# Attention banked by sequence, with normalisation in smaller pieces, and expert products ahead of the last output product

**Profiler page.** How to read it: one execution, slowest core, us unless ns; L and a number is a source line. 1 busy time by engine, 2 the same in 40 slices (tenths; PEclk the granted TensorE clock), 3 DMA queues, 4 the chain that set the end, 5 groups by cost and what they waited for, 6 DMA issues and landing times.

```text
span 942.4 us, 10472 instructions
## 1 busy us (share of the span) xinstructions
PE 912.6 (97%) x2798; PEld 465.4 (49%) x2798; DVE 670.0 (71%) x1153; ACT 521.5 (55%) x858; POOL 93.9 (10%) x86
## 2 busy tenths in 40 slices
PE   9999999999999999997999999999999999999998
PEld 3566646665566556664444444343443443334443
DVE  3566657667676667766544486899999999756665
ACT  5555455554655455552110143989898989884222
POOL 0000000000000000000000011123332323401000
PEclk9999999999999999999899999999999999999999
DMA  9200000000000002100354520000000000043333
GB/s 353 114 0 1 1 1 3 1 0 1 0 3 0 0 0 59 35 1 1 98 145 140 155 67 23 0 1 0 1 0 1 0 1 0 1 91 69 75 83 91
DMA packets 17502, 38.15 MB, mean 40 GB/s; under 512 B 2416, under 2 KB 2672, under 8 KB 16944
## 3 DMA queue, kind: packets, MB, share of 16 engines
q1 hardware_dynamic: 17456, 37.61, 14.3%
HBM read 36.16 MB, written 1.44 MB: 40 GB/s over the span
## 4 chain that ended last, share of the span: by engine, by line
PE 83%; ACT 7%; issue 4%; DVE 3%; POOL 0%; ACTq 0%; DVEq 0%; POOLq 0%
PE bank L415 11%; PE bank L423 7%; PE bank L436 6%; PE bank L533 6%; PE bank L521 5%; PE bank L668 5%; PE bank L399 4%; PE bank L616 4%; PE bank L794 3%; PE bank L776 3%; PE bank L657 3%; PE bank L425 3%; PE bank L437 3%; PE bank L782 3%; PE bank L407 3%
## 5 line engine op out<-in xcount | busy, mean ns | idle before, releaser
L415 PE MATMUL bank<-stack,wfeat 128*128 128x512 f32 x256 | 133.0, 604 | 3.6 <-ACT stack L963 3.2
L971 ACT ACTIVATE feat<-bank 128x512 f32<-128x512 f32 x128 | 75.9, 593 | 69.6 <-PE bank L415 67.9
L1547 DVE TENSOR_TENSOR scores<-bank,consts 128x384 f32<-128x384 f32 x128 | 71.4, 557 | 46.4 <-PE bank L425 45.7
L980 ACT ACTIVATE hr<-bank,vec 64x512 f32<-64x512 f32 x64 | 43.6, 682 | 97.8 <-PE bank L437 96.9
L423 PE MATMUL bank<-feat 128*128 128x256 f32 x256 | 83.6, 408 | 5.7 <-DVE scores L1547 2.2
L1554 DVE SCALAR_TENSOR_TENSOR hr<-bank,hr 64x512 f32<-64x512 f32 x64 | 44.1, 689 | 57.7 <-ACT hr L986 56.6
L423 PEld LDWEIGHTS bank<-feat 128*128 128x128 f32 x256 | 40.3, 188 | 84.7 <-issue 69.0
L436 PE MATMUL bank<-scores,v_aug 128*128 128x256 f32 x256 | 77.7, 385 | 0.0
L1651 DVE SCALAR_TENSOR_TENSOR hh<-bank,gb 128x512 f32<-128x512 f32 x64 | 44.0, 689 | 46.4 <-PE bank L521 45.4
L657 PE MATMUL bank<-wk,wrwkv 128*128 128x512 f32 x128 | 61.6, 602 | 5.3 <-ACT feat L1140 5.0
L521 PE MATMUL bank<-nrm,wmoe 128*128 128x512 f32 (+1 forms) x128 | 65.9, 601 | 0.0
(11 more groups left out here) (191 smaller groups left out, 1678.5 us busy)
## 6 DMA issues: line engine op xcount, KB each, us to landing
gb<-gates SPq DMA_DIRECT2D x96, 256.0 KB, 4.1
wrwkv<-in_wrwkv_dram SPq DMA_DIRECT2D x1, 3328.0 KB, 19.2
wgu<-in_wgu_dram SPq DMA_DIRECT2D x1, 1088.0 KB, 20.8
x<-in_x_dram SPq DMA_DIRECT2D x4, 256.0 KB, 4.5
wmoe<-in_keys_dram SPq DMA_DIRECT2D x1, 1024.0 KB, 9.9
wmoe<-in_vals_dram SPq DMA_DIRECT2D x1, 1024.0 KB, 11.7
out_dram<-x SPq DMA_DIRECT2D x4, 256.0 KB, 6.3
wdn<-in_wdn_dram SPq DMA_DIRECT2D x1, 576.0 KB, 21.7
```

What stands on the lines that cost most here:

```text
L415: pe.matmul(bank[FEAT[f % 2]][:, :], wfeat[:, h, :], stack[:, s, h, :], start=True, stop=True).then_inc(S["feat_done"], 1)
L971: act.activation(feat[:, p % 2, i // 2, i % 2, :], bank[FEAT[i % 2]][:, :], ACT.Exp).then_inc(S["feat_exp"], 1)
L1547: dve.tensor_tensor(scores[:, i, :], bank[SC][:, 0:3 * P], causal, ALU.mult).then_inc(S["masked"], 1)
```

**Old kernel.**

- time, median of 3 runs: 944.54 us (943.25 to 947.67)
- the profiled execution: 944.19 us, span 942.4 us, mean granted TensorE clock 0.996
- TensorE busy: 912.6 us, 97% of the span
- VectorE busy: 670.0 us, 71%
- ScalarE busy: 521.5 us, 55%
- VectorE copy into `stack` (L1536), 64x512: 64 times, 695 ns each
- VectorE `excess` (L1554), 64x512: 64 times, 689 ns each
- VectorE `scale` (L1560), 64x512: 64 times, 685 ns each
- ScalarE logarithm into `hr` (L980), 64x512: 64 times, 682 ns each
- TensorE idle, 10 to 440 us, by what it waited for: ScalarE `stack` 3.2 us, VectorE `scores` 2.2 us, ScalarE `feat` 1.9 us, VectorE `x` 0.5 us

**Computes.**

```python
def _causal_linear_attention(qp, kp, v):
    def step(carry, qkv):
        S, z = carry
        q_t, k_t, v_t = qkv
        S = S + jnp.einsum('bhd,bhe->bhde', k_t, v_t)
        z = z + k_t
        num = jnp.einsum('bhd,bhde->bhe', q_t, S)
        den = jnp.einsum('bhd,bhd->bh', q_t, z) + EPS
        return ((S, z), num / den[..., None])
    ...
qp = _favor_plus(q, W_feat)
kp = _favor_plus(k, W_feat)
y = _causal_linear_attention(qp, kp, v)
return y @ Wo
...
scores = jax.nn.relu(jnp.einsum('nd,edf->nef', xt, keys))
scores = scores * gate_full[:, :, None]
out = jnp.einsum('nef,efv->nv', scores, values)
```

**Modification.** The two banks of `attend` now hold one sequence each (both heads) in place of one head each (both sequences). ScalarE's logarithms and exponential, and VectorE's `excess` and `scale`, work on 256 columns of one sequence at a time: six ScalarE instructions in place of three for a pair, eight VectorE ones in place of four; `correct` stays whole. All eight now stand at the head of VectorE's iteration, before the copy and the first mask; before, they stood between the copy and the masks. `correct` moves ahead of the third mask. At the end of the last group the first two `hidden` products are put between the two halves of `scale`, and TensorE makes up to four expert products up and two down before the last output product. The experts' sums of the first group go to the bank of the scores, the others to one of the attention banks.

```diff
--- before.py
+++ after.py
@@ -60,10 +60,10 @@
 PER_GROUP = [
     (2 * NT, ["v_done"]),
     (NT, ["v_evac", "v_evac2"]),
-    (NP, ["inv_ready", "scaled", "yt_copied", "wo_done"]),
-    (16, ["inv_logged", "proj_done", "stack_odd", "stack_even", "odd_copied", "av_done",
+    (NP, ["yt_copied", "wo_done"]),
+    (16, ["inv_ready", "scaled", "proj_done", "stack_odd", "stack_even", "odd_copied", "av_done",
          "up_done", "h_done", "down_done"]),
-    (32, ["feat_done", "feat_exp", "score_done", "masked"]),
+    (32, ["inv_logged", "feat_done", "feat_exp", "score_done", "masked"]),
     (C1, ["g_done", "silu_done", "su_done", "h1_done", "down1_done"]),
     (C1 - 1, ["u_done"]),
     (3, ["gate_norm"]),
@@ -428,10 +428,10 @@
                 def attend(p, b):
 
                     pe.wait_ge(S["masked"], 32 * g + 4 * p + 2 * b + 2)
-                    pe.wait_ge(S["scaled"], 8 * g + p)
+                    pe.wait_ge(S["scaled"], 16 * g + max(2 * p + b - 1, 0))
                     for h in range(2):
                         sc = scores[:, 2 * b + h, :]
-                        o = bank[AV[h]][:, b * T:(b + 1) * T]
+                        o = bank[AV[b]][:, h * T:(h + 1) * T]
                         v0, v1 = (v_aug[:, 2 * b + i, p, h:h + 2, :].rearrange("p a e -> p (a e)") for i in range(2))
                         pe.matmul(o, v0, sc[:, 0:T], start=True, stop=False)
                         mm = pe.matmul(o[:, P:T], v1, sc[:, T:T + P], start=False, stop=True)
@@ -521,11 +521,6 @@
                 pe.matmul(bank[b][:, :], keys[:, c * P:(c + 1) * P], group(nrm, g),
                           start=True, stop=True).then_inc(S["up_done"], 1)
 
-            pe.wait_ge(S["feat_exp"], 32 * NG + 32)
-            for c in range(2):
-                up(1, c, 2 + c)
-            project_out(NG, NP - 1)
-
             def down(g, c, b):
                 if c == 0:
                     pe.wait_ge(S["x2_added"], g)
@@ -533,21 +528,26 @@
                 pe.matmul(bank[b][:, :], vals[:, c, :], hh[:, c % 3, :], start=(c == 0),
                           stop=(c == C0 - 1)).then_inc(S["down_done"], 1)
 
+            pe.wait_ge(S["feat_exp"], 32 * NG + 32)
+            pe.wait_ge(S["masked"], 32 * NG + 32)
+
             def experts0(g, first):
                 for c in range(C0 + 2):
-                    if c < C0 and not (first and c < 2):
+                    if c < C0:
                         up(g, c, 2 + c % 2)
                     if c >= 2:
-                        down(g, c - 2, 6)
+                        down(g, c - 2, SC if first else AV[1])
                     if first:
-                        if c == 1:
+                        if c == 3:
+                            project_out(NG, NP - 1)
+                        if c == 4:
                             pe.wait_ge(S["x1_added"], NG + 1)
                             center_group(norm_moe0(NG), group(x, NG), SIDE)
-                        if c == 3:
+                        if c == 6:
                             variance_group(norm_moe0(NG), SIDE0[0], SIDE)
-                        if c == 6:
+                        if c == 9:
                             logits(NG, E0, SIDE)
-                        if c == 12:
+                        if c == 14:
                             turn_gates(NG, E0, SIDE)
                     else:
                         j = g - 1
@@ -971,19 +971,18 @@
                     act.activation(feat[:, p % 2, i // 2, i % 2, :], bank[FEAT[i % 2]][:, :],
                                    ACT.Exp).then_inc(S["feat_exp"], 1)
 
-                def log_sums(p):
-
-                    act.wait_ge(S["av_done"], 16 * g + 2 * p + 2)
-                    act.wait_ge(S["scaled"], 8 * g + p)
+                def invert_sums(p, b):
+
+                    act.wait_ge(S["av_done"], 16 * g + 2 * p + b + 1)
+                    act.wait_ge(S["scaled"], 16 * g + max(2 * p + b - 1, 0))
+                    cols = slice(b * T, (b + 1) * T)
                     for h in range(2):
                         rows, dens = slice(64 * h, 64 * h + 64), slice(64 - 64 * h, 128 - 64 * h)
-                        act.activation(rden[rows, :], bank[AV[h]][dens, :], ACT.Ln, bias=den_eps[dens, :],
-                                       scale=math.exp(-DEN_SHIFT)).then_inc(S["inv_logged"], 1)
-
-                def invert_sums(p):
-
-                    act.wait_ge(S["inv_logged"], 16 * g + 2 * p + 2)
-                    act.activation(rden, rden, ACT.Exp, bias=den_shift, scale=-1.0).then_inc(S["inv_ready"], 1)
+                        act.activation(rden[rows, cols], bank[AV[b]][dens, h * T:(h + 1) * T], ACT.Ln,
+                                       bias=den_eps[dens, :], scale=math.exp(-DEN_SHIFT)).then_inc(S["inv_logged"], 1)
+                    act.wait_ge(S["inv_logged"], 32 * g + 4 * p + 2 * b + 2)
+                    act.activation(rden[:, cols], rden[:, cols], ACT.Exp, bias=den_shift,
+                                   scale=-1.0).then_inc(S["inv_ready"], 1)
 
                 j = g - 1
                 for p in range(NP):
@@ -997,16 +996,16 @@
                     if side and p == 1:
                         gate_exp(j, E0)
                     if p >= 1:
-                        log_sums(p - 1)
-                        invert_sums(p - 1)
+                        invert_sums(p - 1, 0)
+                        invert_sums(p - 1, 1)
                     exps(p, 3)
                     if side and p == 0:
                         rstd_group(norm_moe0(j), SIDE0, OUT)
                 if not final:
                     values(g + 1, 1)
                     values(g + 1, 3)
-                log_sums(NP - 1)
-                invert_sums(NP - 1)
+                invert_sums(NP - 1, 0)
+                invert_sums(NP - 1, 1)
                 if not final:
                     values(g + 1, 6)
                     values(g + 1, 7)
@@ -1527,6 +1526,15 @@
                 xg = group(x, g)
                 dve.tensor_tensor(xg, bank[OUT][:, :], xg, ALU.add).then_inc(S["x1_added"], 1)
 
+            def hidden(g, c, b):
+                slot = c // 2 % SLOTS
+                dve.wait_ge(S["up_done"], 16 * g + c + 1)
+                dve.wait_ge(S[f"spread_{slot}"], 32 * (2 * (g - 1) + c // 2 // SLOTS + 1))
+                dve.wait_ge(S["down_done"], 16 * g + max(c - 2, 0))
+                dve.scalar_tensor_tensor(out=hh[:, c % 3, :], in0=bank[b][:, :], scalar=0.0,
+                                         in1=gb[:, slot, c % 2, :], op0=ALU.max,
+                                         op1=ALU.mult).then_inc(S["h_done"], 1)
+
             def attend_group(g, first, final):
                 def copy_odd(p, s):
                     dve.wait_ge(S["proj_done"], 16 * g + 2 * p + s + 1)
@@ -1546,25 +1554,25 @@
                     dve.wait_ge(S["av_done"], 16 * g + (2 * (p - 1) + i // 2 + 1 if p else 0))
                     dve.tensor_tensor(scores[:, i, :], bank[SC][:, 0:3 * P], causal, ALU.mult).then_inc(S["masked"], 1)
 
-                def excess(p, h):
-
-                    rows, dens = slice(64 * h, 64 * h + 64), slice(64 - 64 * h, 128 - 64 * h)
-                    dve.wait_ge(S["inv_ready"], 8 * g + p + 1)
+                def scale(p, b):
+
+                    cols = slice(b * T, (b + 1) * T)
+                    dve.wait_ge(S["inv_ready"], 16 * g + 2 * p + b + 1)
                     dve.wait_ge(S["yt_copied"], 8 * g + p)
-                    dve.scalar_tensor_tensor(out=off[rows, :], in0=bank[AV[h]][dens, :], scalar=DEN_EPS,
-                                             in1=rden[rows, :], op0=ALU.add, op1=ALU.mult)
-
-                def scale(p, h):
-                    rows = slice(64 * h, 64 * h + 64)
+                    for h in range(2):
+                        rows, dens = slice(64 * h, 64 * h + 64), slice(64 - 64 * h, 128 - 64 * h)
+                        dve.scalar_tensor_tensor(out=off[rows, cols], in0=bank[AV[b]][dens, h * T:(h + 1) * T],
+                                                 scalar=DEN_EPS, in1=rden[rows, cols], op0=ALU.add, op1=ALU.mult)
                     dve.wait_ge(S["wo_done"], 8 * g + p)
-                    ins_ = dve.scalar_tensor_tensor(out=yt[rows, :], in0=bank[AV[h]][rows, :], scalar=-1.0,
-                                                    in1=rden[rows, :], op0=ALU.mult, op1=ALU.mult)
-                    if h == 1:
-                        ins_.then_inc(S["scaled"], 1)
+                    for h in range(2):
+                        rows = slice(64 * h, 64 * h + 64)
+                        ins_ = dve.scalar_tensor_tensor(out=yt[rows, cols], in0=bank[AV[b]][rows, h * T:(h + 1) * T],
+                                                        scalar=-1.0, in1=rden[rows, cols], op0=ALU.mult, op1=ALU.mult)
+                    ins_.then_inc(S["scaled"], 1)
 
                 def correct(p):
 
-                    dve.wait_ge(S["scaled"], 8 * g + p + 1)
+                    dve.wait_ge(S["scaled"], 16 * g + 2 * p + 2)
```

(58 more changed lines are left out.)

**Outcome.** Change in run time: +2.0%.

The changed kernel takes 964.52 us (median, 961.44 to 965.57) where the kernel before takes 944.47 us beside it: a ratio of 1.0202, with a 95% interval of 1.0167 to 1.0236. It is slower, as forecast, but the 957.5 us was 7 us too low, and the time lies above the range of 948 to 963 us. The profiled execution took 965.57 us, with a span of 963.8 us against 942.4 us: 21.4 us more.

A forecast was written before the change was run, and what follows sets the result against it. TensorE bounds attention, VectorE close behind. Losses of 11.8 us (pairs), 3 us (third iterations) and 6 us (group ends) make +20.8 us; gains of 6.5 to 7 and 0.7 us leave about +13 us: 957.5 us, range 948 to 963 us.

The forecast's parts named there:

- A pair of heads 0.59 us slower: Twenty iterations whose scaling waits for the output product: mask ends at 424.4 us, score starts 0.59 us later, +11.8 us.
- The size of a half piece: A 256-column VectorE instruction: 0.42 us, halfway between 0.28 us for 128 columns and 0.56 us for 384.
- Group ends, 1.4 us each: Group ends, where a value copy also stands before the mask: 1.4 us lost three times.
- the later value copies: Value copies later at the group ends: 0.4 us lost three times.
- The end of the last group gives 6.5 to 7 us back: Four expert products of about 0.86 us fill TensorE's 4.0 us idle and keep the clock up: 6.5 to 7 us gained.
- ScalarE's earlier inverse 0.7 us: ScalarE's inverse, coming earlier, gives back some 0.7 us more.
- The last scores of the last group, 0.6 us: The one group end put at 0.6 us lost, in place of the 1.4 us of three others.
- The third iterations of the four groups, 3 us in all: Third iteration of each of the four groups: perhaps 3 us lost in all.
- The way to the other side, a mask that is absorbed and 938 us: Shorter pieces or an earlier inverse absorb the delayed mask; only the end gain is left, near 938 us; faster given 0.09.

**Why the direction was right and the size too small.**

**The main cause of the measured 20 us is the order of VectorE's work.** All of a pair's scaling now stands ahead of the first mask, for which TensorE waits, and its writes wait for the output product before. In the old order one `excess` stood ahead of VectorE's copy, one between the copy and the first mask, and the writes behind the second and third masks. The changed kernel with VectorE's old order, all else kept, took 932.8 us, so that the order costs 31.7 us of 964.5 us. The rest of the change saves: the expert products ahead of the last output product 5.8 us (the old kernel with these alone took 937.9 against 943.8 us), and the smaller pieces with the banks by sequence another 5.1 us (937.9 to 932.8 us). 31.7 less 5.8 less 5.1 is 20.8 us, against the kernel before at 943.8 us; the changed kernel itself was measured beside 944.5 us, hence the 20 us. What makes up the 5.1 us (banks, pieces, and the halves of the last scaling around VectorE's first two expert products) wasn't taken apart.

**A pair of heads 0.59 us slower: right.** The prediction added up VectorE's work from the end of the output product, six half pieces of 0.42 us, a copy and a mask. The mask ended 4.88 us after the output product began, as that sum has it, in place of 4.21 us, and a pair took 12.50 us in place of 11.90 us. Twenty intervals lost 12.6 us, for 11.8 forecast. With the outputs in two tiles, so that the writes don't wait, the same order took 11.87 us a pair in the last group and the kernel 950.7 us: the wait is 13.8 us of the price.

The size of a half piece was interpolated to 0.42 us between a copy of 128 columns and a mask of 384, other kinds of instruction, and the trace has 422 ns against 689 ns for a whole `excess`: half the columns cost 61% of the time. The Trainium skill, "VectorE: DVE Perf Modes", in its section on the TRN2 errata, gives (N + 151)/0.96 ns for an f32 `tensor_tensor` add of N columns. Carried over to these instructions, as an estimate, it makes 424 ns of 256 columns and 691 ns of 512, and the trace's 422 and 689 ns agree.

**Group ends, 1.4 us each: right.** From the sixth to the seventh output product groups 1 to 3 lost 1.38, 1.31 and 1.30 us, and behind it, for the later value copies, 0.9 us in all where 1.2 us was forecast.

**The end of the last group gives 6.5 to 7 us back, and ScalarE's earlier inverse 0.7 us: right in sum.** Expert products fill the hole ahead of the last output product. In the trace, the stretch from that product to the end of group 1's experts is 7.5 us shorter, and TensorE is busy in it at a granted clock of 1.00.

**The last scores of the last group, 0.6 us: wrong.** This is the step that failed most. The prediction put the late mask there at 0.6 us and the clock at nothing, without a reason. The second score product did come only 0.7 us later (4.41 in place of 3.68 us after the output product began). But TensorE idled 1.89 us ahead of it, and from there its granted clock was 0.50, the lower level (1.2 GHz), until about 469 us. From the sixth to the seventh output product this cost 4.6 us, of which 3.9 us is the clock: three score blocks took 6.1 us in place of 4.0 us at the upper level, and the products with the values 4.4 us in place of 2.6 us. With the old order at this one place the clock stayed at 1.00, the stretch took 9.87 in place of 14.95 us and the kernel 960.3 us, 4.2 us less. By the mean clocks the fall came in none of that kernel's four runs. It did come once in five runs of the kernel before with only the expert products moved, where the idle was 1.00 us: the late mask makes it likely, and that the length of the idle decides it isn't shown. The prediction counted what the new products would do for the clock after the last pair, and left the clock alone where the change itself makes TensorE idle.

**The third iterations of the four groups, 3 us in all: too small.** The first group lost nothing in sum: its first output product came 0.8 us earlier. From the last output product of one group to the first of the next, the three other heads lost 2.8, 2.7 and 1.4 us, 6.9 us together. VectorE reached the scaling late, after the routing of the tokens, and from there the scaling, the copy and the mask took it 4.7 us (265.71 to 270.40 us in group 3's head), so that TensorE idled 1.93 us. After idles of 1.92 and 1.93 us the clock fell for a few microseconds in two of the three heads; after 1.90 us, in the third, it stayed at 1.00 and the head lost only 1.4 us. The head between groups 2 and 3 took 32.7 us in the changed kernel and 31.3 us in the one that differs from it only at the last group's end, where the clock didn't fall in this head; that puts the price of a fall at 1.4 us. The two falls in the heads, some 2.8 us by that estimate, and the 3.9 us in the last scores are most of the 7 us by which the forecast of 957.5 us was too low.

**The way to the other side, a mask that is absorbed and 938 us: didn't happen.** There was no slack to absorb it: in the kernel before the score already began 0.15 us after the mask. The pieces do gain something, and more than the 0.7 us that was granted to the early inverse: with the old order the mask ends 0.14 us earlier in each pair, since the first `excess` is over before the output product begins, and a pair takes 11.69 or 11.78 us in place of 11.90 us. The changed order hid this gain.

**The clock makes part of the spread.** The changed kernel's four runs took 961.4 us at a mean granted clock of 0.996 and 964.3 to 965.6 us at 0.991 or 0.992; the kernel before took 943.1 to 944.0 us at 0.996 and up to 947.8 us at 0.991. At the same mean clock of 0.996 the difference is about 18 us, and the rest of the median's difference goes with the lower mean clock of the changed kernel's runs. The stretch of the last scores at 0.50 would alone make 0.995 (an estimate from the profile), so the run at 0.996 probably went without it. One profile per kernel was kept, and where the clock fell in the other runs isn't seen.

**What to carry to other kernels.**

Smaller pieces are for letting a consumer start early; that gain is kept only if the instruction that the busiest engine waits for next still stands ahead of them in the in-order program of their engine. Before work is moved ahead of such an instruction, add up all of it from the last event that any of it waits for (here the reader of a single output tile) and compare the end with the busy engine's present wait. If the new idle of TensorE comes to a microsecond or two, as here, price the granted clock behind it as well, from a stretch of the same trace at the lower level, and count it as something that may come in one run and not in the next.

**What the runs showed of the hardware.**

The granted clock fell after far shorter idles than the 3.21 us ahead of its fall in the kernel before: in the last scores after 1.89 us in the changed kernel, after 1.27 us with two output tiles, and once, in the old order, after 1.00 and 0.74 us, where TensorE was busy 2.26 of 4 us. But it didn't fall each time: after 1.90 us ahead of group 4's second score product, and after 1.93 us ahead of group 3's in the kernel that differs only at the last group's end, it stayed at 1.00. In the changed kernel it was back at about 469 us; TensorE had worked without a gap since 464.2 us, at 0.50.

It isn't set by the program alone. The old kernel with only the expert products moved took 937.4 to 938.0 us in four runs at a mean clock of 0.999 or 1.00, and 941.9 us in one at 0.995, in whose trace the last scores ran at 0.50 and took 4.1 us longer. The Trainium skill, "TensorE: Matmul & The Clock Gate", in the part on the clock gate, says that a monitor sets the clock by how busy TensorE has been recently, and that the moment of a change varies from run to run. The runs agree with the second: the same program fell in one run and, by the mean clocks, not in four others. With the first they are consistent, as each fall came behind idle time, but no run tests it alone. The kernel with the old order and the new pieces had its clock at 1.00 in all four runs, and they lie within 0.9 us.
